# Other PSUM banks for the key and query projection and the router logits, and logits in matmuls of 128 output rows

**Profile.** The page is one execution under the profiler, slowest core; times in us unless marked ns, Lnnn a source line. Parts: engine busy times, 40 slices in busy tenths (PEclk is TensorE's granted clock), DMA queues, the critical chain, the costliest instruction groups (busy, mean ns, idle before and its releaser), DMA issues.

```text
span 1176.1 us, 39860 instructions
## 1 busy us (share of the span) xinstructions
PE 1099.5 (93%) x13588; PEld 933.7 (79%) x13588; DVE 900.5 (77%) x3167; ACT 717.0 (61%) x1565; POOL 544.6 (46%) x699
## 2 busy tenths in 40 slices
PE   6899999999985899999999799999999979999998
PEld 4777777777762799999999577777777768999997
DVE  4778878888977545455554699999999979988886
ACT  4777778877750455555555577777777744444443
POOL 2112566555677343434443766666666422222230
PEclk7999999999996899999999899999999999999999
DMA  7223311111112333333332222222222100000000
GB/s 199 74 77 91 92 56 56 52 55 51 57 40 85 85 94 96 95 90 98 94 94 84 57 48 51 52 47 47 49 52 51 25 2 10 27 18 27 18 18 27
DMA packets 116778, 71.85 MB, mean 61 GB/s; under 512 B 51736, under 2 KB 105240, under 8 KB 116632
## 3 DMA queue, kind: packets, MB, share of 16 engines
q1 hardware_dynamic: 108440, 53.13, 16.7%
q0 software_dynamic: 8192, 16.79, 4.8%
HBM read 45.88 MB, written 22.94 MB: 59 GB/s over the span
## 4 chain that ended last, share of the span: by engine, by line
PE 70%; DVE 8%; issue 8%; ACT 7%; POOL 3%; SPq 2%; DMA 2%; DVEq 0%; ACTq 0%; POOLq 0%
PE ps_m L1722 11%; PE ps_m L1504 8%; PE ps_p L1492 7%; PE ps_s L1454 5%; PE ps_p L1608 5%; PE ps_m L1608 4%; PE ps_s L1464 4%; PE ps_s L1708 3%; PE ps_s L1709 3%; PE ps_s L1710 3%; PE ps_m L1480 3%; ACT Kbd L748 2%; PE ps_s L1596 2%; PE ps_s L1598 2%; PE ps_s L1597 2%
## 5 line engine op out<-in xcount | busy, mean ns | idle before, releaser
L969 DVE TENSOR_REDUCE mx<-ps_s 128x8 f32<-128x512 f32 x256 | 168.7, 680 | 38.7 <-PE ps_s L1454 38.3
L1504 PEld LDWEIGHTS ps_m<-Vbd,PT 128*64 128x64 f32 x4096 | 137.9, 138 | 48.4 <-issue 42.5
L708 ACT ACTIVATE PT<-ps_p 128x512 f32<-128x512 f32 x256 | 152.7, 597 | 27.9 <-PE ps_p L1492 26.3
L1504 PE MATMUL ps_m<-Vbd,PT 128*64 128x18 f32 x4096 | 158.3, 213 | 0.2 <-ACT PT L708 0.2
L785 ACT ACTIVATE Kbd<-ps_s,c 128x512 f32<-128x512 f32 x128 | 87.7, 687 | 113.8 <-PE ps_s L1598 113.6
L1492 PE MATMUL ps_p<-cst,Pr 128*128 128x128 f32 x1024 | 156.1, 281 | 0.4 <-DVE orow L1232 0.4
L571 POOL TENSOR_TENSOR spare<-spare 1x1 f32<-1x1 f32 x99 | 21.2, 214 | 286.3 <-DVE b1s L1315 147.4
L647 POOL DMA_INDIRECT w1a<-louts,gi x128 | 126.6, 989 | 38.6 <-issue 29.5
L1722 PE MATMUL ps_m<-xn3T 128*128 128x128 f32 x1136 | 138.2, 275 | 0.0
L1722 PEld LDWEIGHTS ps_m<-xn3T 128*128 128x128 f32 x1136 | 132.8, 192 | 0.0
L850 ACT ACTIVATE xn3T<-ps_s,b1s 128x256 f32<-128x256 f32 x284 | 111.6, 475 | 25.9 <-PE ps_s L1710 25.9
(11 more groups left out here) (219 smaller groups left out, 2682.8 us busy)
## 6 DMA issues: line engine op xcount, KB each, us to landing
xn3T<-lists SPq DMA_DIRECT2D x71, 128.0 KB, 2.1
louts<-xn3T SPq DMA_DIRECT2D x71, 128.0 KB, 1.8
ctxg<-in_ctxT SPq DMA_DIRECT2D x32, 256.0 KB, 2.9
Kbd<-in_ctxT SPq DMA_DIRECT2D x512, 8.0 KB
out<-x SPq DMA_DIRECT2D x16, 256.0 KB, 2.3
w1a<-in_L_ffn_W SPq DMA_DIRECT2D x8, 256.0 KB
w2a<-in_L_ffn_W SPq DMA_DIRECT2D x8, 256.0 KB
Pr<-in_ctxT SPq DMA_DIRECT2D x16, 128.0 KB, 2.4
```

Source lines behind the costliest of these rows:

```text
L708: return nc.scalar.activation(dst, src, ACT.Copy)
L969: V.tensor_reduce(mx[g.par][:, q, :], per_key(ps_s[:, q, :]), AX, ALU.max).then_inc(max_done, 1)
L1504: ins = mm((bank7, bank6)[pr][S * b:S * b + S, VW * j:VW * (j + 1)], PT[c][:, P * i + S * b:P * i + S * b + S], Vbd[g.par][:, 2 * pr + b, ...
```

**Starting point.**

| what | value |
|---|---|
| median of 3 runs | 1180.37 us (1178.71 to 1184.44) |
| the profiled execution, its own time | 1178.71 us |
| its span in the profile | 1176.1 us |
| granted TensorE clock, mean | 0.969 |
| TensorE busy (PE) | 1099.5 us, 93% |
| TensorE weight loads (PEld) | 933.7 us, 79% |
| VectorE busy (DVE) | 900.5 us, 77% |
| ScalarE busy (ACT) | 717.0 us, 61% |
| GpSimd busy (POOL) | 544.6 us, 46% |
| chain that ended last | PE 70%, DVE 8%, issue 8%, ACT 7%, POOL 3% |

**Task.**

```python
x = x + tanh(g_xattn[0]) * L0_xattn(layernorm(x), ctx, ctx)     # 16 heads of 8, q/k/v with biases
x = x + tanh(g_ffn[0]) * L0_ffn(layernorm(x))                   # 8 experts, top 2, gelu
x = x + tanh(g_xattn[1]) * L1_xattn(ctx, ctx, layernorm(x), mask)
x = x + tanh(g_ffn[1]) * L1_ffn(layernorm(x))                   # 4 experts, depth chosen by a small gate
# the router of layer 0:  logits = x @ router_w.T        (128 -> 8)
# the gate of layer 1:    x @ gate_w, x @ dp_w1          (128 -> 4 and 128 -> 64, in one product of 68 columns)
```

**Patch.** The names of two banks are exchanged: the logits go to bank 0 of `ps_s` and the keys and queries to bank 1. The waits follow the banks: the key and query projection waits for both subtractions of the step before, the logits for the first alone, and the wait for both subtractions ahead of the scores is dropped. The logits of 128 tokens are one matmul with 128 output rows, where they were two with 64. The ring of banks in the experts of layer 1 is turned by one, from (n + 2) % 4 to (n + 1) % 4.

```diff
--- before.py
+++ after.py
@@ -338,7 +338,7 @@
         base = cst[:, C_BASE:C_BASE + E0]
         bank6, bank7 = ps_m[:, 0, :], ps_m[:, 1, :]
 
-        kq_bank, lg_bank, rk_bank, v_bank = (ps_s[:, i, :] for i in range(4))
+        lg_bank, kq_bank, rk_bank, v_bank = (ps_s[:, i, :] for i in range(4))
 
 
         ones_ready, arrays_in = sem("ones_ready"), sem("arrays_in")
@@ -782,7 +782,7 @@
                 wait(act, y1_done, u * 4 + (k - 1))
                 for f in range(FB1):
                     act.wait_ge(h1_done, u * 8 + (2 * k + f + 1))
-                    nc.scalar.activation(hD[k % 2][:, f, :], ps_s[:, (2 * k + f + 2) % 4, :], ACT.Relu,
+                    nc.scalar.activation(hD[k % 2][:, f, :], ps_s[:, (2 * k + f + 1) % 4, :], ACT.Relu,
                                          bias=c1[:, (k % 4) * FB1 + f:(k % 4) * FB1 + f + 1]).then_inc(relu_done, 1)
 
             def step(g):
@@ -1430,7 +1430,6 @@
 
                 if g.plus(-4).real():
                     pe.wait_ge(lg_read, g.plus(-4).count(1, 1))
-                wait(pe, sub_done, g.count(2, 0))
                 pe.wait_ge(kq_ready, g.count(1, 1))
                 ranks_before = router_due(g, -5, 1) if g.layer == 0 else None
                 if ranks_before:
@@ -1508,7 +1507,7 @@
 
             def keys_queries(g):
 
-                wait(pe, sub_done, g.count(2, -1))
+                wait(pe, sub_done, g.count(2, 0))
                 if g.layer == 0:
                     pe.wait_ge(ctx_in[g.par], g.half_count())
                     mm(kq_bank[:, 0:GT], wk[0][:, :], ctxg[g.par][:, :, 0, :], start=True, stop=True)
@@ -1549,14 +1548,12 @@
                 ins.then_inc(xt2_done, 1)
 
             def logits(g):
-                scores_read(pe, g.plus(3), 1)
+                scores_read(pe, g.plus(3), 0)
                 pe.wait_ge(xn2T_ready, g.count(1, 1))
                 w = (wr0, wr1)[g.layer]
                 n = w.shape[1]
                 for t in range(2):
-                    for r in range(2):
-                        ins = mm(lg_bank[S * r:S * r + S, n * t:n * t + n], xn2T[g.par][:, P * t + S * r:P * t + S * r + S],
-                                 w[:, :], start=True, stop=True)
+                    ins = mm(lg_bank[:, n * t:n * t + n], xn2T[g.par][:, P * t:P * t + P], w[:, :], start=True, stop=True)
                 ins.then_inc(lg_done, 1)
 
             def ranks(g, step_):
@@ -1593,9 +1590,9 @@
 
                     wait(pe, relu_done, u * (4 * E1) + (n - 3))
                     w = slice(F1 * e + P * f, F1 * e + P * f + P)
-                    mm(ps_s[:, (n + 2) % 4, :], v1h[:, w], xh[c % 2], start=True, stop=False)
-                    mm(ps_s[:, (n + 2) % 4, :], v1h[:, w], xl[c % 2], start=False, stop=False)
-                    mm(ps_s[:, (n + 2) % 4, :], v1l[:, w], xh[c % 2], start=False, stop=True).then_inc(h1_done, 1)
+                    mm(ps_s[:, (n + 1) % 4, :], v1h[:, w], xh[c % 2], start=True, stop=False)
+                    mm(ps_s[:, (n + 1) % 4, :], v1h[:, w], xl[c % 2], start=False, stop=False)
+                    mm(ps_s[:, (n + 1) % 4, :], v1l[:, w], xh[c % 2], start=False, stop=True).then_inc(h1_done, 1)
 
             def rows1(u, k):
                 e = k % E1
```

**Forecast.** ScalarE was taken to close the first attention layer's group period, TensorE to bound the second's. Minus 1.6 us for logits plus 1 to 2 us for late subtractions made nothing, 1180 us; predicted 1179.5 us, range 1173 to 1188.

**Effect.** Change in run time: +0.62%.

The changed kernel takes 1186.88 us (median of 14 runs, 1184.08 to 1191.33), the kernel before 1179.86 us (median of 14 runs beside them, 1177.65 to 1184.44). The ratio is 1.0062, with a 95% interval of 1.0049 to 1.0075: slower by 0.6%, about 7 us. The forecast was no change, at 1179.5 us.

The account below looks back on a forecast made before the run.

Parts of the forecast that it names:

- the side that had been given a chance of 0.22: Whole kernel: slower by over 0.5%, chance 0.22; within 0.5% had 0.62, faster by over 0.5% had 0.16.
- The wide logits were to save about 0.05 us a group of layer 1: Logits on TensorE, second attention layer: four records for eight, estimated to save about 0.05 us a group, 1.6 us.
- halving the busy time of the whole line: Logits, second layer: eight records take 0.46 us; at most half saved, 0.23 us x 32 groups = 7 us.
- The later projection in layer 0 was to be absorbed: First attention layer: projection starts about 0.28 us later; 0.2 us spare at ScalarE and 0.77 us TensorE idle absorb it.
- The strongest other way that the prediction named: First layer: ScalarE's 0.2 us margin missing in most groups, 0.28 us 32 times, plus 9 us, 1189 us; no separate chance.
- In layer 0 a changed cost of the logits falls into idle time: First attention layer: the saving from fewer logits records falls into TensorE's idle time, so it gives nothing there.
- In layer 1 a few groups with a late subtraction were to lose 0.6 us each: Second attention layer: projection waits in a few groups with late second subtraction, about 0.6 us each, plus 1 to 2 us.
- The dropped wait ahead of the scores was to give nothing: Ahead of the scores: the dropped wait was long met already, so removing it gives nothing.

**Why the prediction was wrong.**

The prediction was no change, 1179.5 us; the change made the kernel slower by 0.62% (0.49 to 0.75), 1186.88 us. The time lay inside the stated range of 1173 to 1188 us, but on the side that had been given a chance of 0.22.

**The main cause** is the wide form of the logits in layer 1. With the wide logits alone the kernel took 1184.48 us against 1179.40 (ratio 1.0033, 1.0019 to 1.0046; the quotient of the two medians is 1.0043); with everything else of the change and the logits in halves it took 1180.40 us (1.0006, 0.9991 to 1.0022). In the trace the logits take 0.49 us to the next matmul's start instead of 0.29, and since TensorE bounds this layer, a usual group of it takes 9.27 us instead of 9.11.

**The wide logits were to save about 0.05 us a group of layer 1, 1.6 us in all: this is the step that failed, with its sign. They cost 0.16 us a group.** The argument counted records (eight become four) and the columns that stream through them. Neither sets the time. From the start of one record to that of the next the wide form takes 0.112 us, with 8 columns streaming in layer 0 as with 68 in layer 1; the narrow form takes 0.029 us a record, again in both. What differs is the width: 128 columns of weights loaded for 128 output rows, or 64 for 64. Half as many records of double width came out at twice the time, 0.45 us for 0.23. That it is the load, and not something else in a matmul of that width, is the likely reading, and no run separates the two. The prediction saw that each record "loads weights twice as wide" and then sized the term by halving the busy time of the whole line. Rows to size it by, in blocks with 18 and 128 columns streaming, were in the trace before: 16 records of 64 columns of weights take 0.58 us to the start of the block behind them, and the 4 records of 128 columns in that block take 0.59 us to the start of the next, at 855.53.

```profile
854.36 0.65 PE L1504 MATMUL ps_m<-Vbd,PT 128*64 128x18 f32 x16
...
854.94 0.66 PE L1492 MATMUL ps_p<-cst,Pr 128*128 128x128 f32 x4
```

On the wide load the Trainium skill bears, in "TensorE: Matmul & The Clock Gate", section "LDWEIGHTS (loading the stationary operand)": the time of a load goes by its columns, columns / 1.2 in ns. Its estimate for 128 columns is 107 ns, and the trace agrees within 5% (0.112 us a record). For 64 columns the same rule gives an estimate of 53 ns, and here the trace differs: 0.029 us a record. The measurement decides. The Trainium skill, in "TensorEngine Tiling (Array Packing)", section "When to Use Tiling", lists a left operand of at most 64 columns as a case for doubled column tiling; halving the 53 ns gives an estimate of 27 ns, near what the trace has. Whether the overlap of the two halves is the reason stays open: with the matmuls of one half put after those of the other instead of alternating, the kernel took as long as before (1.0000, 0.9984 to 1.0016) and the logits still took 0.29 us.

Of the 0.21 us by which the four wide records exceed the eight narrow ones, 0.05 us do not show: the second wide record starts 0.059 us after the first. That leaves the 0.16 us by which the usual group grew. A changeover from 128-column to 64-column loads, which takes 0.09 us, is in both forms in layer 1, ahead of the narrow logits and behind the wide ones, so it does not count in the difference.

**The later projection in layer 0 was to be absorbed: right.** Waiting for both subtractions was to start the key and query projection about 0.28 us later, to end it at 158.10 and to leave 0.2 us to spare at ScalarE. The trace of the changed kernel has a wait of 0.30 us, a start 0.40 us later and an end at 158.21, with ScalarE starting at 158.31, 0.10 us to spare, and the scores where they had been. Layer 0 takes 321.1 us, 321.6 before. The strongest other way that the prediction named, this margin failing in layer 0 and 9 us more, came close in its time (1189 us) by luck: it had nothing to do with what happened.

**In layer 0 a changed cost of the logits falls into idle time: right,** for a cost and not for the saving that was forecast. There the wide logits took 0.54 us instead of 0.23, and with them alone the usual distance stayed 10.10 us.

**In layer 1 a few groups with a late subtraction were to lose 0.6 us each, 1 to 2 us in all: right in kind and sum, not in detail.** In the changed kernel six groups lose time there, five of them about 0.2 us and one 0.4, 1.5 us together. With wide logits and the later wait, and the old banks, there are four such groups, 1.0 us together, and the kernel took 1185.29 us against 1179.50 (1.0051, 1.0034 to 1.0067); with wide logits alone there is none.

**The dropped wait ahead of the scores was to give nothing.** No row shows a gain: with the logits in halves and the rest of the change in place the usual distances were 10.10 and 9.11 us, as before.

**What stays open.** By the ratios the two parts alone (wide logits, and the rest of the change) add up to 0.39% and the whole is 0.62%, a gap no larger than the intervals together allow. In the traces, without the first three distances of layer 1, its attention is 1.5 us longer in the changed kernel than with wide logits alone, and 1.4 us longer with wide logits and the later wait; the waits found make up 1.5 and 1.0 us. Some 1 to 3 us more lie in the first three distances of layer 1, where the granted clock is at 0.50 for part of the time. The three kernels with the later wait took longest there (29.2, 28.2 and 27.2 us, for 26.1, 26.6 and 25.6 without it), but this is one profile of each, and no run isolated it.

**What to carry to other kernels.**

Price a matmul with few streaming columns by its weight loads, from a row of the same load shape in the same trace, and not by its number of instructions: here four f32 records with loads of 128 columns took twice as long as eight with 64 (0.45 us for 0.23). A merge of small matmuls like these, with at most 68 columns streaming, pays only if the merged form's loads are no dearer than the loads they replace. Read the price from the starts of single records inside a block: the time to the next block also holds the changeover from one width to another, 0.09 us here. A wait moved to a later event costs nothing in the usual group if the trace shows it already met, but look at the groups in which that event is late, above all on an engine that has no idle time.

**What the runs showed of the hardware.**

- A record that loads 64 columns of f32 weights does not cost half of one that loads 128, but about a quarter: 0.029 us from record to record against 0.112, inside blocks of such records, with 8 and with 68 columns streaming. The durations of the single records, which overlap, do not show it: for the logits of layer 0 the view of the tile has 138 ns a load of 64 columns and 190 ns a load of 128 (the first line is from the kernel before, the second from the changed one):

```profile
L1558 PEld LDWEIGHTS ps_s<-wr,xn2T x184: 138/138/138, 66.0 to 291.3; 128*64 128x64 f32 x184
```

```profile
L1556 PEld LDWEIGHTS ps_s<-wr,xn2T x92: 186/190/192, 66.5 to 291.7; 128*128 128x128 f32 x92
```

- The order in which narrow matmuls go to the lower and upper half of the output rows had no effect: 0.29 us for the eight records either way.
- From a block with 128-column loads to one with 64-column loads, both f32, TensorE took 0.09 us longer in layer 1 than to the next record with 128: 0.205 us from the last wide logits record for a spacing of 0.112, and 0.31 us from the second record of the projection for 0.22.
